# All tasks of a three-layer attention kernel placed anew among the sixteen steps of a slot

## The chip, the cores and the metric

The kernel runs on one core of a Trainium2 chip. The metric is the device time of one execution in microseconds (us). Engines are named as in the profile: PE (matrix products) with its weight loads PEld, DVE (vector), ACT (scalar), POOL (gpsimd) and SP (the queue that issues the transfers).

## The reference

Sixteen sequences of 256 rows by 256 features pass through three attention layers, 16 heads of 16 features each:

```python
def mha(x, kv, Wq, Wk, Wv, mask, causal):
    Q, K, V = (einsum of x, kv, kv with Wq, Wk, Wv) * mask
    energy = Q @ K.T                                   # per head
    lengths = sum(energy[:, :, 0, :] != 0, -1)         # from the first row of each head
    energy = where(cols >= lengths, -inf, energy)      # and the causal triangle in layer 0
    return softmax(energy / 4) @ V * mask

x1 = layernorm(x + mha(x, x, ..., mask0, causal=True))           # layer 0
x2 = layernorm(x1 + mha(x1, context, ..., mask1, causal=False))  # layer 1
z  = (relu(x2 @ fc1.T + b1) * mask0) @ fc2.T + b2                # feed-forward, part of layer 1
x3 = layernorm(x2 + z * mask0)
a  = attention(x3, context, key_value_mask) @ Wo.T + bo          # layer 2
y  = layernorm(x3 + a)
```

## The kernel before, in words

**Units and slots.** One sequence in one layer is a unit. There are 48, in rounds of 12: four sequences in layer 0, the same four in layer 1, then in layer 2. The program runs 51 slots of 16 steps each, and every engine runs the same list of tasks, leaving out those it has no part in (`slot_tasks` makes the list, `run` walks it). Each engine takes its own instructions strictly in that order, and the engines are held together by semaphores alone. In slot s four to five units are under way at once:

- since 0 (unit s): queries and keys are projected (`q_a`, `q_b`, `k_a`, `k_b`: two halves each), then values (`v_a`, `v_b`). ACT copies q and k out of PSUM as a high part, POOL makes the low part (`low_part`), and SP gathers all parts in a stack tile (`make_stack`): eight transfers of 128 KB and one row of biases. In layers 0 and 1 that row is `len_bias`: PE multiplies the first query with the keys (`e0`), DVE counts what isn't zero (`count`).
- since 1: one `maxima` a step: PE makes the scores of one head in a bank `mb` of two, DVE reduces it to row maxima.
- since 2 and 3: `max_T` turns the maxima (PE, ACT, then a transfer by SP), four steps later `scores` makes the scores again in a bank `eb` of two, ACT takes the exponentials, and `values` multiplies four heads at a time. Then `take_o`, `o_T`, `divide`, `residual`, `norm`, `scaled`, `x_T` (in layer 2 also `z_T`, `wo_a`, `wo_b`) finish the unit. `norm` ends in a root on POOL, and `scaled` waits for it.
- since 4, in layer 1: `fc1_a`, `fc1_b`, `fc2_a`, `fc2_b`, `ffn_residual`, `ffn_norm`, `ffn_scaled`, `ffn_T`. In layer 0: `row_mask`, `mask_row`.

**What sets the order.** The table `TASKS` gives for every step its tasks, for each how many slots ago its unit began (`since`) and for which layers it holds. In a step come first `maxima`, then `scores`, then perhaps `values`, then the table's tasks in its order.

**Who waits for whom.** `maxima` of head n on PE waits until DVE has reduced head n-2 (`mb_free`). The first `maxima` of a slot waits for all nine transfers of its stack (`stack_ready`). `max_T` waits for the last reduction of the slot before, and in layer 0 for two more small DVE instructions. `fc2_a` waits for ACT's relu of `fc1_b`; `ffn_T` and `x_T` wait for DVE's `ffn_scaled` and `scaled`; `row_mask` waits for the gain and bias that POOL applies after `scaled` (`gained`). Small products share three banks `pj` in turn.

**Kinds of slot.** Slots 8 to 11 of a round carry feed-forward work and project the units of layer 2: the prediction calls these 16 slots (8 to 11, 20 to 23, 32 to 35, 44 to 47) heavy. The other 28 of slots 4 to 47 are light: remainders 0 to 3 (slots 12 to 15, 24 to 27, 36 to 39) project layer 0, remainders 4 to 7 (slots 4 to 7, 16 to 19, 28 to 31, 40 to 43) project layer 1.

```python
                    if h == 0:
                        pe.wait_ge(stack_ready[u % STACKS], 16 * STACK_DMAS * (u // STACKS + 1))
                    if n >= 2:
                        pe.wait_ge(mb_free, n - 1)
```

## Time and profile before

| what | value |
|---|---|
| median of 3 runs | 1177.16 us (1175.89 to 1180.21) |
| the profiled execution itself | 1177.39 us |
| its span, from first to last instruction | 1175.0 us |
| PE busy | 1059.5 us (90%) |
| DVE busy | 860.9 us (73%) |
| ACT busy | 700.2 us (60%) |
| POOL busy | 433.7 us (37%) |
| chain that ended last | PE 50%, DVE 29%, DVE's queue 8% |

The span is 2.4 us shorter than the execution that it belongs to. Busy PE time is modelled: matmuls overlap, so an instruction's length in a row reaches into the next one, and what PE really spends on a group is read from the start of one group to the start of the next. The page's line of PEclk shows in which slices the clock was not at its upper level. A slot begins with the first `mb` matmul of its unit; in the trace slot 21 runs from 482.30 to 507.35 us, slots 24 to 27 from 558.84 to 645.94, slot 29 from 666.88 to 688.15.

### The profile page before, as it was taken

Reading aid. Unit: us, or ns where it says so; the run is one execution under the profiler, and the core shown is the slowest. Engines: PE = TensorE matmul, PEld = TensorE weight load, DVE = VectorE, ACT = ScalarE, POOL = GpSimd, SP = SyncE. Lnnn points to the kernel's source line nnn. Section 1 sums busy time; section 2 is a strip of 40 time slices with the busy share of each in tenths; the row PEclk is TensorE's granted clock in tenths of the full one; section 3 lists DMA queues with packets and bytes.
Section 4 is the critical chain, followed back from the end, with each engine's and each line's share of the span. In section 5 each row is a group of like instructions: output and inputs, shape, how many; then the busy total and the mean of one; then the engine's idle time right before and its main releaser. Section 6 shows DMA issues by size and latency. Waiting matters only on the chain.

```text
span 1175.0 us, 26240 instructions
## 1 busy us (share of the span) xinstructions
PE 1059.5 (90%) x10112; PEld 752.0 (64%) x10112; DVE 860.9 (73%) x1948; ACT 700.2 (60%) x1400; POOL 433.7 (37%) x377
## 2 busy tenths in 40 slices
PE   3889999999999999999999999998999999998985
PEld 2567756666677766666677766665667775665642
DVE  2767886777777877776878778777777787777652
ACT  2346665666656666666665656656666565665553
POOL 3124444334233434443333434334323343444322
PEclk7799999999999999999999989999999998999998
DMA  7753332224434323233445333223444432323200
GB/s 151 160 87 52 62 58 38 38 46 82 84 81 86 63 38 56 37 52 59 83 86 88 57 60 51 38 37 55 86 79 92 78 53 38 55 42 51 38 20 18
DMA packets 82370, 74.50 MB, mean 63 GB/s; under 512 B 11668, under 2 KB 82116, under 8 KB 82116
## 3 DMA queue, kind: packets, MB, share of 16 engines
q1 hardware_dynamic: 82248, 72.83, 34.6%
q8 instruction: 81, 1.33, 0.6%
q14 instruction: 41, 0.34, 0.1%
HBM read 17.54 MB, written 4.20 MB: 19 GB/s over the span
## 4 chain that ended last, share of the span: by engine, by line
PE 50%; DVE 29%; DVEq 8%; issue 4%; DMA 4%; ACT 3%; SPq 1%; POOL 1%; ACTq 1%; POOLq 0%
PE pj L540 12%; DVE rowmax L949 11%; PE po L697 8%; DVEq L879 6%; PE pj L548 6%; PE mb L649 5%; PE eb L681 4%; PE pj L707 4%; DVE xn L1015 3%; DMA stack<-len_bias 3%; DVE y L977 2%; DVE keep L912 2%; DVE stats L985 2%; DVE blockmax L946 2%; ACT probs L812 1%
## 5 line engine op out<-in xcount | busy, mean ns | idle before, releaser
L812 ACT ACTIVATE probs<-eb 128x512 f32<-128x512 f32 (+1 forms) x768 | 418.7, 563 | 328.8 <-PE eb L681 185.6
L949 DVE TENSOR_REDUCE rowmax<-mb 128x2 f16<-128x512 f32 x512 | 338.7, 691 | 104.6 <-PE mb L649 94.5
L649 PE MATMUL mb<-stack 65*128 65x256 f16 x1024 | 200.8, 278 | 30.1 <-DVE rowmax L949 27.1
L681 PE MATMUL eb<-stack 66*128 66x256 f16 x1024 | 197.8, 275 | 5.4 <-DMA stack<-negmax 2.0
L445 POOL TENSOR_TENSOR hl<-qk,hl 128x512 f16<-128x512 f32 x96 | 113.7, 1184 | 237.1 <-ACTq L796 236.9
L697 PE MATMUL po<-probs,vt 128*32 128x256 f32 x3072 | 197.5, 376 | 1.0 <-ACT probs L812 1.0
L946 DVE TENSOR_REDUCE blockmax<-mb 128x3 f16<-128x384 f32 x256 | 138.0, 554 | 56.1 <-PE mb L646 51.5
L463 POOL TENSOR_TENSOR rstd<-var_eps,minus_half 128x2 f32<-128x2 f32 x64 | 44.9, 702 | 301.4 <-DVE var_eps L990 301.4
L649 PEld LDWEIGHTS mb<-stack 65*128 65x128 f16 x1024 | 84.0, 98 | 107.0 <-DVE rowmax L949 68.7
L697 PEld LDWEIGHTS po<-probs,vt 128*32 128x32 f32 x3072 | 81.4, 111 | 70.4 <-issue 29.9
L681 PEld LDWEIGHTS eb<-stack 66*128 66x128 f16 x1024 | 96.1, 99 | 27.3 <-ACT probs L812 10.7
L540 PE MATMUL pj<-xT,w_sb 128*128 128x256 f32 x384 | 99.1, 395 | 0.0
L475 POOL TENSOR_TENSOR x<-xn,rows_sb 128x512 f32<-128x512 f32 x48 | 61.1, 1272 | 51.6 <-DVEq L1019 51.6
L643 PE MATMUL mb<-stack 65*128 65x128 f16 x256 | 58.2, 227 | 22.7 <-DMA stack<-len_bias 15.1
L540 PEld LDWEIGHTS pj<-xT,w_sb 128*128 128x128 f32 x384 | 70.8, 198 | 9.7
L645 PE MATMUL mb<-stack 65*128 65x256 f16 x256 | 71.7, 280 | 0.0
L675 PE MATMUL eb<-stack 66*128 66x256 f16 x256 | 70.6, 276 | 0.4 <-ACT probs L812 0.4
L817 ACT COPY oT<-po 128x512 f32<-128x512 f32 x96 | 56.5, 588 | 19.4 <-PE po L697 19.4
L492 POOL TENSOR_TENSOR ctxm<-ctx_hl,mrow 128x1024 f16<-128x1024 f16 x16 | 34.2, 2138 | 85.9 <-ACTq L830 85.9
L1015 DVE TENSOR_SCALAR xn<-y,meanvar,rstd 128x256 f32<-128x256 f32 x128 | 59.9, 509 | 5.8 <-POOL rstd L463 5.8
L548 PE MATMUL pj<-x_hl,w_hl 128*128 128x256 f16 x384 | 56.9, 290 | 8.0 <-DVE w_hl L1042 8.0
L482 POOL TENSOR_TENSOR x<-x,rows_sb 128x512 f32<-128x512 f32 x48 | 61.5, 1282 | 6.9
(105 smaller groups left out, 1872.2 us busy)
## 6 DMA issues: line engine op xcount, KB each, us to landing
stack<-hl SPq DMA_DIRECT2D x384, 128.0 KB, 4.2
stage<-in_xT SPq DMA_DIRECT2D x16, 256.0 KB, 3.4
x<-in_x SPq DMA_DIRECT2D x16, 256.0 KB, 2.9
stage<-in_ctxT SPq DMA_DIRECT2D x16, 256.0 KB, 3.4
out_y<-xn SPq DMA_DIRECT2D x16, 256.0 KB, 2.2
rows_sb<-in_rows SPq DMA_DIRECT2D x1, 1408.0 KB, 8.2
w_sb<-in_weights SPq DMA_DIRECT2D x1, 1280.0 KB, 11.5
stack<-negmax SPq DMA_DIRECT2D x48, 8.0 KB, 1.8
```

The costliest lines, as they stand in the source:

```text
L445: pool.tensor_tensor(hl[u % 2][:, side, 1], qk[u % 2][:, side], hl[u % 2][:, side, 0], ALU.subtract).then_inc(lo_ready, 1)
L540: mm = pe.matmul(dst, lhs(k), rhs(k), start=(k == 0), stop=(k == KT - 1))
L548: mm = pe.matmul(dst, lhs(a, k), rhs(b, k), start=(n == 0), stop=(n == len(order_of_parts) - 1))
L645: pe.matmul(dst[:, P:3 * P], st[rws, 0, h, P:SEQ], st[rws, 1, h, :], start=True, stop=False)
L649: mm = pe.matmul(dst[:, t * SEQ:(t + 1) * SEQ], st[rws, 0, h, t * P:(t + 1) * P], st[rws, 1, h, :], start=True, stop=True)
L675: pe.matmul(dst[:, 0:SEQ], st[:, 1, h, 0:P], st[:, 0, h, :], start=True, stop=False)
L681: mm = pe.matmul(dst[:, t * SEQ:(t + 1) * SEQ], st[:, 1, h, t * P:(t + 1) * P], st[:, 0, h, :], start=True, stop=True)
L697: mm = pe.matmul(po[VW * j:VW * (j + 1), g % 2, lo:SEQ], vt[u % VTILES][:, t, HG * g + j, :], pr[:, j, t * SEQ:t * SEQ + SEQ - lo], start= ...
L812: act.activation(probs[g % 2][:, h % HG, 0:cols_used], eb[n % 2][:, 0:cols_used], ACT.Exp, scale=SCALE).then_inc(probs_ready, 1)
L946: dve.tensor_reduce(blocks[:, h, :], src[:, 0:3 * P].rearrange("p (b t) -> p b t", b=3), AX_X, ALU.max).then_inc(mb_free, 1)
L949: dve.tensor_reduce(most[:, :, h], src[:].rearrange("p (t k) -> p t k", t=ST), AX_X, ALU.max).then_inc(mb_free, 1)
L1015: a = dve.tensor_scalar(xn[:, t, :], y[:, t, :], meanvar[:, t, 0:1], rstd[:, t:t + 1], ALU.subtract, ALU.mult)
```

## The change

The table is written anew. Every engine runs the same instructions; only their order changes, and with it which of the three `pj` banks a small product gets. Two of its lines, the step in which the heavy slots' feed-forward stood and the step to which the layer-2 queries moved:

```diff
-    7: [("residual", 3, (1,)), ("k_b", 0, (1,)), ("q_a", 0, (2,)), ("q_b", 0, (2,)), ("k_b", 0, (0,)),
-        ("residual", 3, (0,))],
...
-    14: [("v_a", 0, (0,)), ("fc1_a", 3, (1,)), ("fc1_b", 3, (1,))],
...
+    9: [("q_a", 0, (2,)), ("norm", 3, (1,)), ("residual", 3, (0,))],
+    10: [("q_b", 0, (2,)), ("z_T", 3, (2,)), ("e0", 0, (0,)), ("count", 0, (0,))],
```

In words, by step: layer-2 queries go from step 7 to 9 and 10, layer-2 keys from 2 and 3 to 4 and 6; `fc1` goes from step 14 to steps 0 and 1 of the next slot, right before `fc2` in steps 2 and 3 (before: 0 and 1); `ffn_scaled` goes from 4 to 6, `ffn_T` from 6 to 8; `scaled` and `x_T` of layer 1 go from 10 and 12 to 12 and 14, those of layer 0 from 10 and 13 to 14 and step 1 of the next slot; layer-0 `o_T` and `divide` go from 6 to 8, layer-0 `norm` from 8 to 12; for layer 0 keys go from 6 and 7 to 7 and 8, `count` from 11 to 10; for layer 1 keys go from 5 and 7 to 7 and 8, `e0` from 9 to 11 with `count` in 11 as before. `row_mask` goes from step 0 to 1. A file line less stands above the engines' code, so line numbers after the change are one lower.

PE in heavy slot 21, from the queries of layer 2 on (`xT1,w_sb`: the queries; `mb`, `eb`: `maxima` and `scores` of a step; `po`: `values`; `w_hl,ctx_hl1`: half of v; `ident,xn`: `x_T`). Before:

```order
L540 MATMUL pj1<-xT1,w_sb 128x256 x4
L649 MATMUL mb0<-stack2 128x256 x2
L681 MATMUL eb0<-stack1 128x256 x2
L649 MATMUL mb1<-stack2 128x256 x2
L681 MATMUL eb1<-stack1 128x256 x2
L697 MATMUL po<-probs0,vt3 32x256 x8
L548 MATMUL pj2<-w_hl,ctx_hl1 128x256 x6
L649 MATMUL mb0<-stack2 128x256 x2
L681 MATMUL eb0<-stack1 128x256 x2
L548 MATMUL pj2<-w_hl,ctx_hl1 128x256 x6
L649 MATMUL mb1<-stack2 128x256 x2
L681 MATMUL eb1<-stack1 128x256 x2
```

After those twelve rows, eleven more stand before the next slot's first row, `mb0<-stack0`: four `mb` and `eb` pairs, `x_T`, one `values` and the four matmuls of `fc1`. After the change, from the queries' second half:

```order
L539 MATMUL pj1<-xT1,w_sb 128x256 x2
L648 MATMUL mb1<-stack2 128x256 x2
L680 MATMUL eb1<-stack1 128x256 x2
L648 MATMUL mb0<-stack2 128x256 x2
L680 MATMUL eb0<-stack1 128x256 x2
L648 MATMUL mb1<-stack2 128x256 x2
L680 MATMUL eb1<-stack1 128x256 x2
L696 MATMUL po<-probs1,vt3 32x256 x8
L648 MATMUL mb0<-stack2 128x256 x2
L680 MATMUL eb0<-stack1 128x256 x2
L574 MATMUL pj2<-ident,xn 128x128 x4
L547 MATMUL pj0<-w_hl,ctx_hl1 128x256 x6
```

Then come one more pair and the other half of v, and the next slot begins: five pairs, one `values`, `x_T` and v are left behind the queries, where there were eight pairs, two `values`, v, `x_T` and `fc1`.

PE at the feed-forward's first product, around the start of slot 21 (`xT1,w_sb` is `fc1` here, `w_sb,hT` is `fc2`). Before:

```order
L540 MATMUL pj0<-xT1,w_sb 128x256 x4
L649 MATMUL mb1<-stack1 128x256 x2
L681 MATMUL eb1<-stack0 128x256 x2
L649 MATMUL mb0<-stack2 128x256 x2
L681 MATMUL eb0<-stack0 128x256 x2
L661 MATMUL pj1<-ident16,rowmax1 16x128 x2
L540 MATMUL pj2<-w_sb,hT 128x256 x2
```

After:

```order
L660 MATMUL pj0<-ident16,rowmax1 16x128 x2
L539 MATMUL pj1<-xT1,w_sb 128x256 x2
L648 MATMUL mb1<-stack2 128x256 x2
L680 MATMUL eb1<-stack0 128x256 x2
L696 MATMUL po<-probs0,vt2 32x256 x8
L539 MATMUL pj1<-xT1,w_sb 128x256 x2
L648 MATMUL mb0<-stack2 128x256 x2
L680 MATMUL eb0<-stack0 128x256 x2
L539 MATMUL pj2<-w_sb,hT 128x256 x2
```

Between `fc1` and `fc2` stood two pairs and `max_T`; now one pair stands there.

DVE at the end of a light slot that projects layer 1, slot 17 (`rowmax<-mb`: the reductions; `nonzero` to `len_bias`: `count`; `stats` to `var_eps`: `norm`; `xn`: `scaled`; `vt1<-pj`: `keep_T` of the next slot). Before:

```order
L1015 TENSOR_SCALAR xn<-y,meanvar,rstd 128x256 x2
L949 TENSOR_REDUCE rowmax0<-mb1 128x2
L908 TENSOR_SCALAR nonzero<-pj2 16x256
L910 TENSOR_REDUCE length<-nonzero 16x1
L912 TENSOR_SCALAR keep<-iota,length 16x256
L913 TENSOR_SCALAR len_bias1<-iota,length 16x256
L949 TENSOR_REDUCE rowmax0<-mb0 128x2
L949 TENSOR_REDUCE rowmax0<-mb1 128x2
L949 TENSOR_REDUCE rowmax0<-mb0 128x2
L949 TENSOR_REDUCE rowmax0<-mb1 128x2
L949 TENSOR_REDUCE rowmax1<-mb0 128x2
L919 COPY vt1<-pj0 128x32
```

After:

```order
L909 TENSOR_REDUCE length<-nonzero 16x1
L911 TENSOR_SCALAR keep<-iota,length 16x256
L912 TENSOR_SCALAR len_bias1<-iota,length 16x256
L948 TENSOR_REDUCE rowmax0<-mb0 128x2
L984 BN_STATS stats<-y 128x6 x2
L987 BN_AGGR meanvar<-stats 128x2 x2
L989 TENSOR_SCALAR var_eps<-meanvar 128x2
L948 TENSOR_REDUCE rowmax0<-mb1 128x2
L948 TENSOR_REDUCE rowmax0<-mb0 128x2
L1014 TENSOR_SCALAR xn<-y,meanvar,rstd 128x256 x2
L948 TENSOR_REDUCE rowmax0<-mb1 128x2
L948 TENSOR_REDUCE rowmax1<-mb0 128x2
```

`norm` and `scaled` of layer 0 now stand between `count` and the slot's last reduction, for which the next slot's `max_T` waits.

## Rows read from the trace of the kernel before

**Rows 1.** The page, part 1: busy time, share of the span, instructions

```profile
PE 1059.5 (90%) x10112; PEld 752.0 (64%) x10112; DVE 860.9 (73%) x1948; ACT 700.2 (60%) x1400; POOL 433.7 (37%) x377
```

**Rows 2.** Windows of slots: stretch, length, busy per engine, clock, DMA share, GB/s

```profile
558.84:645.94 87.10, 84.06 (x912) 62.03 (x913) 68.10 (x156) 53.88 (x105) 30.66 (x28) 1.00 0.47 87
93.46:178.96 85.50, 80.45 (x840) 59.05 (x838) 69.36 (x165) 54.68 (x112) 36.13 (x28) 1.00 0.32 58
734.48:836.33 101.85, 92.81 (x780) 64.31 (x778) 75.86 (x167) 64.71 (x133) 40.37 (x37) 0.98 0.30 48
786.18:811.25 25.07, 22.91 (x196) 15.60 (x194) 18.85 (x43) 16.15 (x34) 11.04 (x11) 1.00 0.34 54
759.77:786.18 26.41, 24.25 (x197) 17.14 (x194) 19.61 (x43) 16.14 (x34) 11.03 (x11) 0.94 0.27 42
```

**Rows 3.** Timeline of PE, heavy slot 21: start, length, what [idle before, releaser]

```profile
482.30 0.38 PE L649 MATMUL mb<-stack 65*128 65x256 f16 x2
...
492.89 0.66 PE L575 MATMUL pj<-ident,xn 128*128 128x128 f32 x4 [0.93 <-DVE xn L1015]
...
494.75 1.97 PE L540 MATMUL pj<-xT,w_sb 128*128 128x256 f32 x8
...
497.61 1.07 PE L697 MATMUL po<-probs,vt 128*32 128x256 f32 x16
...
505.18 1.89 PE L540 MATMUL pj<-xT,w_sb 128*128 128x256 f32 x8
506.91 0.38 PE L649 MATMUL mb<-stack 65*128 65x256 f16 x2
...
507.35 0.38 PE L649 MATMUL mb<-stack 65*128 65x256 f16 x2
```

**Rows 4.** Timeline of SP, the same slot: last five transfers of the stack

```profile
498.46 2.48 SPq L365 DMA_DIRECT2D stack<-hl  x4
500.99 0.60 SPq L373 DMA_DIRECT2D stack<-key_bias  x1
```

**Rows 5.** Line L373 alone: from issue to landing, all 16 of them

```profile
DMA to landing us min/median/max: 3.5/3.9/5.1
```

**Rows 6.** Timeline of ACT behind `fc1`, end of the same slot

```profile
507.11 0.84 ACT L842 ACTIVATE hT<-pj,cols_sb 128x256 f32<-128x256 f32 x2 [1.13 <-PE pj L540]
```

**Rows 7.** Timeline of DVE, the same heavy slot

```profile
486.91 0.88 DVE L977 SCALAR_TENSOR_TENSOR y<-pj,mask,x 128x256 f32<-128x256 f32 x2 [1.58 <-PE pj L540]
...
491.28 1.56 DVE L1015 TENSOR_SCALAR xn<-y,meanvar,rstd 128x256 f32<-128x256 f32 x2 [0.29 <-POOL rstd L463]
...
495.03 0.36 DVE L964 RECIPROCAL rden<-pj 128x16 f32<-128x16 f32 x2
...
496.31 0.70 DVE L949 TENSOR_REDUCE rowmax<-mb 128x2 f16<-128x512 f32 x1
```

**Rows 8.** Timeline of PE, light slot 29: `max_T` and `o_T`

```profile
667.53 0.28 PE L661 MATMUL pj<-ident,rowmax 128*16 128x128 f16 x2
...
675.40 1.04 PE L707 MATMUL pj<-ident,oT 128*128 128x128 f32 x8
```

**Rows 9.** Timeline of DVE, light slot 29, from `divide`'s end on

```profile
677.66 0.70 DVE L949 TENSOR_REDUCE rowmax<-mb 128x2 f16<-128x512 f32 x1
...
679.06 0.69 DVE L949 TENSOR_REDUCE rowmax<-mb 128x2 f16<-128x512 f32 x1
...
681.06 1.29 DVE L949 TENSOR_REDUCE rowmax<-mb 128x2 f16<-128x512 f32 x2
682.26 0.73 DVE L1015 TENSOR_SCALAR xn<-y,meanvar,rstd 128x256 f32<-128x256 f32 x2
...
683.74 0.40 DVE L908 TENSOR_SCALAR nonzero<-pj 16x256 f32<-16x256 f32 x1
...
686.14 3.13 DVE L949 TENSOR_REDUCE rowmax<-mb 128x2 f16<-128x512 f32 x5
```

**Rows 10.** Line L912 (`keep`, part of `count`): durations ns min/median/max

```profile
L912 DVE TENSOR_SCALAR keep<-iota,length x32: 340/916/1324, 16.6 to 1009.3; 16x256 f32<-16x256 f32 x32
```

More of the change, by code:

```diff
@@ L89 @@
-    11: [("take_v", 0, (1,)), ("e0", 0, (0,)), ("count", 0, (0, 1))],
-    12: [("x_T", 3, (1,))],
-    13: [("norm", 3, (2,)), ("keep_T", 0, (0,)), ("take_o0", 2, ANY), ("split_context", 2, (0,)),
-        ("x_T", 3, (0,))],
-    14: [("v_a", 0, (0,)), ("fc1_a", 3, (1,)), ("fc1_b", 3, (1,))],
-    15: [("v_b", 0, (0,)), ("scaled", 3, (2,))],
+    0: [("max_T", 2, ANY), ("keep_T", 1, (1,)), ("fc1_a", 4, (1,)), ("take_v", 1, (2,))],
+    1: [("fc1_b", 4, (1,)), ("x_T", 4, (0,)), ("row_mask", 4, (0,)), ("key_on", 0, (2,))],
@@ new lines @@
+    2: [("fc2_a", 4, (1,))],
+    3: [("fc2_b", 4, (1,)), ("ffn_residual", 4, (1,))],
+    4: [("keep_T", 1, (0,)), ("mask_row", 4, (0,)), ("q_a", 0, (0, 1)), ("k_a", 0, (2,)), ("ffn_norm", 4, (1,)),
+        ("split_x", -1, (0,))],
+    5: [("last_values", 3, ANY), ("take_o1", 3, ANY), ("mask0", 2, (0,))],
+    6: [("q_b", 0, (0, 1)), ("k_b", 0, (2,)), ("o_T", 3, (1, 2)), ("ffn_scaled", 4, (1,)), ("divide", 3, (1, 2))],
+    7: [("k_a", 0, (0, 1)), ("q0", 0, (0, 1))],
+    8: [("k_b", 0, (0, 1)), ("ffn_T", 4, (1,)), ("o_T", 3, (0,)), ("divide", 3, (0,)), ("residual", 3, (1,))],
@@ L95 @@
+    15: [("v_b", 0, (0, 2)), ("scaled", 3, (2,)), ("take_v", 0, (0,))],
 }
```

16 lines of the change are left out of this document (5 added, 11 removed).

## The prediction

> **What bounds the kernel now.** I read the page's busy line first, then windows of whole slots, then the timelines of one heavy and one light slot. PE is busy in 90% of the span and DVE in 73% [rows 1], so neither is a bound by its sum alone: PE stands still because its strict order makes it wait for DVE, ACT or a transfer. The windows say where [rows 2]: four light slots that project layer 0 take 87.10 us with PE busy 84.06, so 3.04 idle; four that project layer 1 take 85.50 with 5.05 idle; a heavy slot takes 25.07 with PE busy 22.91. The heavy ones are the dear ones, and there a step with much DVE work is what PE waits for: in slot 21 it stands 0.93 us before `ffn_T` because `ffn_scaled` isn't done [rows 3].
>
> There is a second limit that no wait of a heavy slot shows, because it is just met. The next slot's first `maxima` needs the whole stack. In slot 21 the queries end at 494.75 + 1.97 = 496.72 [rows 3]. SP issues their four transfers from 498.46 and the bias row at 500.99 [rows 4]; that lands 3.9 later [rows 5], at 504.89. So a stack is ready 8.17 us after the queries' last matmul, and the slot that needs it begins at 507.35 [rows 3], 2.46 us later. That slack is all there is.
>
> **The heavy slots: the queries end late.** The change moves the queries from step 7 to 9 and 10. Before them now stand, in addition: `fc1`, 506.91 - 505.18 = 1.73; one `values`, 1.07, with the two changes of tile around it 1.10; and three pairs of `maxima` and `scores`, each 507.35 - 506.91 = 0.44, so 1.32 [rows 3]. The queries ended 496.72 - 482.30 = 14.42 after the slot's start. In that stand waits: about 1.1 from start to start at `ffn_T` (0.93 of it shown as idle) and some 0.6 in pieces of 0.3 before `max_T` and a `scores`, which my reading of the same timeline gives as an estimate; they come from DVE's backlog in steps 3 to 6 and from the slot before, and go. Without waits the queries now end at 14.42 + 4.15 - 1.7 = 16.87.
>
> Two waits are new on this way. `fc2_a` follows `fc1_b` after a single pair. ACT starts the relu 0.20 after PE has gone on to its next group and takes 0.84, until 507.95 [rows 3, 6]; with 0.05 of signal that is 1.09 behind `fc1`, of which a pair hides 0.44: 0.65. Before, the rest of a slot's start hid it. The second is `maxima` of step 9. From `ffn_residual` to `ffn_scaled` DVE took 491.28 - 486.91 = 4.37 [rows 7]; it starts about 0.2 after `fc2_b`. In step 6 now `ffn_scaled` (0.73 where POOL is idle, as in [rows 9]; 1.56 beside POOL [rows 7]) and `divide` (496.31 - 495.03 = 1.28 [rows 7]) follow each other, and the reduction of step 7, 0.70, comes behind both; PE needs it in step 9. That is 0.2 + 4.37 + 0.86 + 1.38 + 0.70 = 7.5 us, less 0.4 for POOL's root that two reductions now cover: 7.1. PE meanwhile has five pairs (2.2), both halves of the keys (1.3), `values` (1.1), `o_T` (0.9) and `ffn_T` (0.5), each an estimate from starts in the same timeline, 6.0 to 6.2. I take 0.85. So the queries end at 16.87 + 1.50 = 18.37, the stack lands at 26.54, and the slot takes that instead of 25.07: +1.47. PE's work behind the queries doesn't fill the 8.17: now 507.35 - 496.72 = 10.63 stand there with waits, and less `fc1`, a `values` and three pairs 6.5 stay, so PE would idle about 2 us before each next slot. Sixteen heavy slots: +23.5.
>
> Bounds of this term: with no new wait and the shortest landing (3.5 [rows 5]) 16.87 + 7.77 = 24.64, a gain of 0.4 a slot, 7 in all; with `ffn_scaled` beside POOL and the longest landing (5.1), 16.87 + 2.35 + 9.37 = 28.6, a loss of 56. I stay with 1.47, nearest to the medians.
>
> **The light slots that project layer 0.** `o_T` now has half of q between itself and the oT copy that it waits for, `count` moves ahead, and the split of the next x comes two steps earlier, so SP is free sooner. Here DVE has 68.10 of 87.10 to do and doesn't lead [rows 2]. I count the whole 3.04 us of PE idle as gone: three such groups, -9.1. At least none of it goes; at most some 4 (modelled ends hide a little idle): 0 to -12.
>
> **The light slots that project layer 1.** Here two limits change places. Now `x_T` and `count` hold PE up. In the new order `o_T` stands in step 8 and DVE has everything from `divide` to `scaled` behind it, and the next `max_T` needs the reduction behind `scaled`. This is a circle: PE from `max_T` to `o_T`, then DVE to the last reduction. PE's part is now 675.40 + 1.04 - 667.53 = 8.91 [rows 8]; two more pairs (0.51 each with layer-0 scores), half of the keys (0.66) and `x_T` (0.45) come in, estimates from starts in the same timeline, so 11.04. DVE's part: from `o_T`'s end to the end of `divide`, 677.66 - 676.44 = 1.22; a reduction and `residual`, 679.06 - 677.66 = 1.40; `norm`, 681.06 - 679.06 less a reduction, 1.40; `scaled`, 0.73 and its drain, 0.87; `count`, 686.14 - 683.74 = 2.40; five more reductions, 3.13, and the last with its signal 0.75 [rows 9]. In `count`, `keep` takes 0.34 at best, 1.23 here [rows 10]; here POOL runs its gain beside it, and in the new order POOL is idle then, so I take 1.51. The sum is 10.28, the circle 21.32, against 688.15 - 666.88 = 21.27 for this slot. So nothing, though DVE's waits in the middle go; the other three of the group come out between -1.2 and +0.5, as POOL's gain of `scaled` now ends just before `row_mask` needs it. I take -0.5 a group, four groups: -2. Bounds: -5.05 a group if PE never waits, +2 if `row_mask` waits 0.5 in each.
>
> The Trainium skill ("SBUF — State Buffer", section "Who interferes with whom") has DVE and GpSimd take a shared pair of ports in turn, each blocking the other; by that `count` is short once POOL is idle, and the circle is 21.32. If the 1.23 had another cause, it would be 22.2, and the four groups would lose up to 14 us more.
>
> Fill and drain carry the same chains in the same succession; I take 0 for them, give or take 2.
>
> **The sum.** +23.5 - 9.1 - 2 = +12.4 on the profiled execution's own 1177.39 (0.2 above the median of the runs): 1189.8, so 1190.
>
> **Rivals.**
>
> *Faster: the light slots give back more than the heavy ones cost.* If DVE's work is spread well enough that PE never waits in light slots, they give 3.04 x 3 + 5.05 x 4 = 29.3; with half of the new waits in heavy slots (+0.7 each, 11) that is -18: 1159. For it: DVE is busy only 69.36 of 85.50 there [rows 2]. Against: the circle above. It decides from the point where a round's light slots give more than its heavy ones cost, 5.9 us.
>
> *No change.* The gains of all light slots and the heavy slots' loss cancel: the new waits in steps 2 and 9 come to half, the heavy slots lose 0.7 each, 11, the light ones give 11: 1177. For it: PE's work sum per slot hardly moves. Against: the 8.17 is fixed.
>
> *Slower still: the clock.* PE would now stand about 2 us before each slot behind a heavy one. In the trace the clock fell within slots where PE waited often: slot 33 ran at 0.94 of the upper level and took 26.41 against 25.07 at 1.00, 1.34 more [rows 2]. If twelve of the sixteen starts pay that, 1190 + 16 = 1206. Against: a fall during the wait for the stack costs nothing until PE has work again. The Trainium skill ("TensorE: Matmul & The Clock Gate", section "HAM oscillation — how this bites in real kernels") tells of a kernel whose waits for a transfer between bursts brought PE back at half clock each time; that speaks for this rival, and the trace agrees only in part, since most heavy slots with 0.93 of wait kept the upper level.
>
> **How the numbers follow.** The forecast has 0.48 (1183 to 1200 by itself), no change 0.22, faster 0.16, slower still 0.14. What a measurement tells apart from no change is 0.5%, 5.9 us, so 1171 to 1183 is same. Slower: 0.48 + 0.14 = 0.62; same 0.22; faster 0.16. The range leaves out the outer half of the faster case and the far end of the clock case: 1165 to 1207.
>
> **What would show it.** In the profile after, heavy slots of 26 to 27 us in which PE's (or its weight loads') idle before the first `mb` matmul ends on a transfer of the stack, key_bias or hl, about 2 us, sixteen times; 0.65 us at the `fc2` product on ACT's hT; a wait of `mb` on the reduction once behind `ffn_T`; no wait at `ffn_T` and `x_T`. Light slots of 83 to 85 us for four in the first kind, and in the second PE waiting at `max_T` or step 4 for a reduction. The prediction is wrong if the heavy slots stay at 25 us: then the queries end earlier than 18 us into the slot, and DVE wasn't late; or if light slots fall below 20 us, and the circle wasn't one.

## The result and the profile after

The changed kernel takes 1227.74 us (median of 4 runs, 1222.79 to 1232.70) against 1176.70 for the kernel before in the same set: 1.0454 times as long, 95% interval 1.0404 to 1.0503. The forecast was 1190, with 1207 as its upper end. The direction was right and the size was not. The profiled execution took 1222.79 us, 45.4 more than the 1177.39 of the one before; all differences of the traces below are against that.

Measured from each slot's first `maxima` to the next one's in both traces, the 44 slots from 4 to 47 changed so:

| slots | before | after | measured | forecast |
|---|---|---|---|---|
| 16 heavy | 411.1 | 444.7 | +33.6 | +23.5 |
| 12 light, project layer 0 | 261.8 | 255.9 | -5.9 | -9.1 |
| 16 light, project layer 1 | 351.3 | 370.2 | +18.9 | -2 |
| fill and drain | | | -1.2 | 0 |

The page's busy line and the engines' shares of its chain of waits, which answer to [rows 1]:

```profile
PE 1078.7 (88%) x10112; PEld 753.1 (62%) x10112; DVE 838.9 (69%) x1948; ACT 716.7 (59%) x1400; POOL 429.6 (35%) x377
...
PE 53%; DVE 18%; DMA 10%; DVEq 5%; ACT 4%; SPq 4%; issue 3%; ACTq 1%; POOL 0%; POOLq 0%
```

DVE is busy 22 us less than before, at the same instructions, and its share of the chain fell from 29% to 18%. Transfers are now 10% of the chain. What PE waited for, over the whole span (us in total, times, longest):

```profile
PE mb L648 <- DVE rowmax L948: 36.7, 47, 1.5
PE mb L648 <- DMA stack<-key_bias: 16.4, 10, 2.3
PE mb L648 <- DMA stack<-len_bias: 14.7, 15, 1.8
...
PE pj L539 <- ACT hT L841: 7.8, 16, 0.5
PE pj L539 <- ACT zT_sb L847: 7.7, 7, 1.6
```

The second row is the forecast wait of heavy slots for the stack: ten times on PE, and twelve (19.8 us) on its weight loads, where sixteen were forecast. The fourth is the forecast wait at `fc2`, sixteen times. Two rows were not forecast. By the third, a slot that follows a light one of the second kind (those that project layer 1) waits for the row that `count` makes, fifteen times. By the fifth, `wo_a` waits for ACT's copy of z: `z_T` went from step 8 to 10 and `wo_a` only from 10 to 11. It costs 1.55 in the last heavy slot of each group; before the change that wait stood once, 0.7 long. Heavy slot 21 in PE's timeline, with the rows that answer to [rows 3]:

```profile
503.43 1.13 PE L539 MATMUL pj<-w_sb,hT 128*128 128x256 f32 x4 [0.49 <-ACT hT L841]
...
511.36 0.63 PE L574 MATMUL pj<-ident,xn 128*128 128x128 f32 x4
512.82 0.39 PE L648 MATMUL mb<-stack 65*128 65x256 f16 x2 [0.83 <-DVE rowmax L948]
...
515.77 1.03 PE L539 MATMUL pj<-xT,w_sb 128*128 128x256 f32 x4
518.08 0.39 PE L648 MATMUL mb<-stack 65*128 65x256 f16 x2 [0.85 <-DVE rowmax L948]
...
524.96 0.28 PE L648 MATMUL mb<-stack 65*128 65x256 f16 x1 [1.58 <-DMA stack<-key_bias]
```

The queries end at 515.77 + 1.03 = 516.80, 18.68 us after the slot's start at 498.12 (forecast 18.37), and the next slot begins 8.16 behind them (forecast 8.17). The wait before `ffn_T` [rows 3] is gone from the idle column. The heavy mechanism is there row by row. Light slot 40 ends so, on PE, SP and DVE:

```profile
987.43 0.39 PE L648 MATMUL mb<-stack 65*128 65x256 f16 x2 [1.06 <-DMA stack<-len_bias]
```

```profile
977.89 4.55 SPq L364 DMA_DIRECT2D stack<-hl  x5
983.26 0.55 SPq L369 DMA_DIRECT2D stack<-len_bias  x1
```

```profile
982.63 0.34 DVE L911 TENSOR_SCALAR keep<-iota,length 16x256 f32<-16x256 f32 x1
982.90 0.33 DVE L912 TENSOR_SCALAR len_bias<-iota,length 16x256 f16<-16x256 f32 x1
```

The q and k parts are issued by 982.44, but `count` ends at 983.23, and its row lands 4.1 us later; the slot's own work was done 1.06 before that. Windows of whole slots (columns as in [rows 2]): heavy slot 21, three heavy ones of the last round, four light ones of each kind:

```profile
498.12:524.96 26.84, 22.92 (x195) 15.56 (x195) 19.27 (x42) 16.31 (x33) 10.99 (x11) 1.00 0.27 40
1054.38:1135.37 80.99, 68.98 (x585) 46.90 (x585) 57.21 (x125) 49.70 (x102) 35.63 (x33) 1.00 0.27 41
581.85:667.79 85.94, 83.23 (x907) 60.64 (x907) 61.84 (x152) 55.02 (x103) 27.39 (x25) 1.00 0.56 88
91.97:184.50 92.53, 85.38 (x837) 60.38 (x837) 70.48 (x168) 56.25 (x111) 35.25 (x29) 0.94 0.37 53
```

The last row is the forecast's worst miss: 92.53 against 85.50 in [rows 2], and its clock column says 0.94, where it said 1.00. At least two causes are mixed in it, a lower clock and longer slots, and the experiments have to part them.

### The profile page after: what moved, and what is told of

Same layout as the page of the kernel before. It is cut to its first block, busy times and chain, and to the rows that moved or that the text cites. A ratio compares the mean times of both kernels' runs of the same rounds, so it can differ in the third digit from the quotient of the medians.

```text
span 1220.5 us, 26240 instructions
## 1 busy us (share of the span) xinstructions
PE 1078.7 (88%) x10112; PEld 753.1 (62%) x10112; DVE 838.9 (69%) x1948; ACT 716.7 (59%) x1400; POOL 429.6 (35%) x377
## 4 chain that ended last, share of the span: by engine, by line
PE 53%; DVE 18%; DMA 10%; DVEq 5%; ACT 4%; SPq 4%; issue 3%; ACTq 1%; POOL 0%; POOLq 0%
PE pj L539 14%; PE po L696 9%; DVE rowmax L948 7%; PE pj L547 6%; PE mb L648 5%; PE eb L680 5%; DMA stack<-len_bias 5%; DVEq L878 4%; DMA stack<-key_bias 3%; SPq L364 3%; PE pj L706 2%; DMA stack<-negmax 2%; DVE y L976 2%; PE mb L644 2%; PE eb L674 2%
## 5 line engine op out<-in xcount | busy, mean ns | idle before, releaser
L811 ACT ACTIVATE probs<-eb 128x512 f32<-128x512 f32 (+1 forms) x768 | 424.4, 562 | 334.4 <-PE eb L680 214.3
L948 DVE TENSOR_REDUCE rowmax<-mb 128x2 f16<-128x512 f32 x512 | 342.5, 693 | 180.3 <-PE mb L648 170.7
L648 PE MATMUL mb<-stack 65*128 65x256 f16 x1024 | 204.3, 282 | 68.6 <-DVE rowmax L948 36.7
L696 PE MATMUL po<-probs,vt 128*32 128x256 f32 x3072 | 200.9, 381 | 1.0 <-ACT probs L811 1.0
L648 PEld LDWEIGHTS mb<-stack 65*128 65x128 f16 x1024 | 84.1, 100 | 158.3 <-DVE rowmax L948 74.9
L444 POOL TENSOR_TENSOR hl<-qk,hl 128x512 f16<-128x512 f32 x96 | 111.1, 1157 | 188.4 <-ACTq L795 188.2
L539 PE MATMUL pj<-xT,w_sb 128*128 128x256 f32 x384 | 111.5, 415 | 0.0
L644 PE MATMUL mb<-stack 65*128 65x256 f16 x256 | 71.9, 281 | 0.0
L822 ACT ACTIVATE xT<-pj,cols_sb 128x256 f32<-128x256 f32 x96 | 49.0, 565 | 25.9 <-PE pj L574 25.9
L642 PEld LDWEIGHTS mb<-stack 65*128 65x128 f16 x256 | 25.2, 98 | 53.8 <-DVE blockmax L945 17.5
```

What stands on the lines that cost most here:

```text
L444: pool.tensor_tensor(hl[u % 2][:, side, 1], qk[u % 2][:, side], hl[u % 2][:, side, 0], ALU.subtract).then_inc(lo_ready, 1)
L539: mm = pe.matmul(dst, lhs(k), rhs(k), start=(k == 0), stop=(k == KT - 1))
L642: pe.matmul(dst[:, 0:P], st[rws, 0, h, 0:P], st[rws, 1, h, 0:P], start=True, stop=False)
L644: pe.matmul(dst[:, P:3 * P], st[rws, 0, h, P:SEQ], st[rws, 1, h, :], start=True, stop=False)
L648: mm = pe.matmul(dst[:, t * SEQ:(t + 1) * SEQ], st[rws, 0, h, t * P:(t + 1) * P], st[rws, 1, h, :], start=True, stop=True)
L696: mm = pe.matmul(po[VW * j:VW * (j + 1), g % 2, lo:SEQ], vt[u % VTILES][:, t, HG * g + j, :], pr[:, j, t * SEQ:t * SEQ + SEQ - lo], start= ...
```

## The experiments

S, L, C, K and F in the expectations are names of theories, each told where it first stands. All ratios are to the kernel before on the same chip, where it took 1168 to 1176 us.

### When does a heavy slot end

The changed kernel, with `fc1` one slot earlier:

```diff
-    0: [..., ("fc1_a", 4, (1,)), ("take_v", 1, (2,))],
-    1: [("fc1_b", 4, (1,)), ("x_T", 4, (0,)), ...],
+    15: [..., ("take_v", 0, (0,)), ("fc1_a", 3, (1,)), ("fc1_b", 3, (1,))],
```

> The changed kernel, with fc1 of layer 1 moved from steps 0 and 1 to the end of step 15 of the slot before. Theory S (a heavy slot lasts until its queries' end plus the 8.2 us to the landed stack): the queries lose fc1 (1.7 us) and the wait of 0.65 at fc2 before them, so they end near 16.3 us into the slot instead of 18.7, the stack is ready at 24.5, and the slot falls from 26.9 to about 25.0, where PE's own work and its other waits (22.9 + 2.1) end it. Twelve heavy slots give 1.9 each, the last of each group about 2, the light slot that takes fc1 in loses up to 1.7: about -28, so 1200 us (1190 to 1208). Rival D (DVE's chain from divide to the reductions sets the heavy slot): the waits on the reductions take over, the slots stay at 26 to 27 and the time at 1218 to 1228.

1190.17 us, 1.0185 (1.0108 to 1.0263), so some 32 us of the change's 51 are gone ((1.0454 - 1.0185) x 1176.7). Three heavy slots in a row, to be held against 80.99 above:

```profile
747.27:820.71 73.44, 67.50 (x586) 46.66 (x584) 57.28 (x125) 48.89 (x100) 34.03 (x31) 1.00 0.30 48
```

S holds: a heavy slot ahead of the last of its group, where it meets no clock fall, went from 26.9 to between 24.2 and 24.7, below the 25.0 expected. Rival D fell: the slots got shorter while the waits on reductions stayed as they were (37.7 us after 36.7). The sixteen light slots that project layer 1 sum to 378.3 after 370.2, as the last of each group now takes `fc1` in. The opposite direction, in the kernel before:

```diff
-    7: [("residual", 3, (1,)), ("k_b", 0, (1,)), ("q_a", 0, (2,)), ("q_b", 0, (2,)), ...
+    9: [("v_a", 0, (2,)), ("e0", 0, (1,)), ("q_a", 0, (2,))],
+    10: [("q_b", 0, (2,)), ("v_b", 0, (2,)), ...
```

> The kernel before, with nothing but the queries of layer 2 moved from step 7 to steps 9 and 10; the feed-forward chain on DVE stays where it was. Theory S: between the old and the new place stand three pairs (1.3), one values (1.1) and v_a (0.8), so the queries end near 17.6 us into the heavy slot instead of 14.4, the stack is ready at 25.8, and a heavy slot gains 0.75: sixteen give +12, so 1189 us (1184 to 1198). Rival D (it is the place of the feed-forward chain on DVE, not the queries' end): 1175 to 1180.

1254.55 us, 1.0715 (1.0631 to 1.0799): S again, but at seven times the price expected. Two things had been left out. Without the queries' products in step 7, PE waits for reductions before steps 8 and 9 (0.3 and 1.3 in slot 32), so the queries ended at 19.55, not 17.6. And fourteen of the sixteen heavy slots now met a fall of the clock, three of the light slots behind them too (24.7 to 27.1 us against 21.6 to 21.9):

```profile
779.80:807.52 27.72, 23.11 (x198) 15.71 (x195) 20.29 (x44) 16.25 (x34) 10.97 (x10) 1.00 0.25 39
836.90:867.55 30.65, 26.04 (x196) 17.08 (x194) 19.98 (x43) 16.23 (x34) 11.03 (x10) 0.89 0.29 44
```

The two experiments with the two kernels give one line. Heavy slots at the upper clock, from PE's timelines:

| kernel | queries end, us into the slot | next slot, behind them | slot |
|---|---|---|---|
| before | 14.42 | 10.63 | 25.06 |
| changed, `fc1` early | 16.01 | 8.19 | 24.20 |
| changed | 18.68 | 8.16 | 26.84 |
| changed, last of a group | 19.07 | 8.45 | 27.52 |
| before, queries late | 19.55 | 8.18 | 27.72 |

Where the queries end 16 us into the slot or later, the slot is their end plus 8.2 to 8.5 (8.2 to 8.9 over all sixteen heavy slots of the changed kernel). Before the change that limit was not reached. In the fourth row, slot 47, it is only nearly the limit: the stack landed 27.2 us into the slot, 3.9 behind the issue of its last row, and PE came 0.3 later, held up by the 1.55 at `wo_a`. The last kernel of this line takes the heavy slots' new order with `fc1` early into the kernel before:

```diff
+    9: [("q_a", 0, (2,)), ("norm", 3, (1,)), ("e0", 0, (1,))],
+    15: [..., ("fc1_a", 3, (1,)), ("fc1_b", 3, (1,))],
```

> The kernel before, with the tasks of heavy slots at their new places but fc1 at the end of the slot before, as in the first experiment. Theory S: the queries end 16.0 us into the slot and the next begins 8.2 to 8.4 behind, so a heavy slot takes 24.3 instead of 25.05 and the last of each group 25.4 instead of 25.1; light slots as before: 4 x (3 x 0.75 - 0.3) = -8 us, 0.990 to 0.996 of before. Rival: the waits of 1.5 and 1.0 for reductions inside these slots bring the clock down more often than the 0.9 at ffn_T did, which costs 4 to 10: 0.998 to 1.005.

1174.26 us, 0.9987 (0.9958 to 1.0016): no difference. That is the rival's range, but not for the rival's reason: the heavy slots did give 13 us (398.2 against 411.1), with fewer clock falls in them than before. The last light slot of each group, which takes `fc1` in at its end, gave back 1.1 each at the upper clock (23.2 against 22.1). In the trace the light slots of both kinds take 6 us more together, so some 6 of the 13 are left; over all runs the medians differ by 1.5.

### The parts of the change alone

Each takes the tasks of one kind of slot to their new steps in the kernel before, as in these lines of the first:

```diff
-    11: [("take_v", 0, (1,)), ("e0", 0, (0,)), ("count", 0, (0, 1))],
+    10: [..., ("e0", 0, (0,)), ("v_a", 0, (1,)), ("scaled", 3, (0,)), ("count", 0, (0,)), ("v_b", 0, (1,))],
+    11: [("take_v", 0, (1,)), ("wo_a", 3, (2,)), ("count", 0, (1,))],
```

> The kernel before, with only the tasks of light slots that project layer 0 at their new places (projections, count and values of layer 0, the output tasks of layer 2, the splits). The comparison of the traces gives -5.9 us for these slots. Theory: it is their own gain (no wait for DVE at the next slot's start, o_T no longer behind the copy of oT), so this kernel is 0.995 of before (0.990 to 0.999). Rival: the gain is left over from the heavy slots, whose wait for the stack lets DVE catch up before the first light slot; then alone it gives nothing, 0.999 to 1.004.

> The kernel before, with only the tasks of light slots that project layer 1 at their new places (projections and count of layer 1, the steps after attention of layer 0). Theory C: the circle from max_T over o_T, divide, norm and scaled back to max_T is longer than before, since its part on PE holds a wait of 0.3 to 0.5 for the maxima that come back by transfer before the first scores; 21.8 to 22.4 a slot at the upper clock instead of 21.4 on average, +10 us, and some clock falls more, +3 to +9: 1.011 to 1.016 of before. Rival P (the prediction's step: these slots keep their time, and what they lost came from the clock falls that heavy slots trigger): 0.998 to 1.004.

> The kernel before, with only the tasks of heavy slots at their new places (projections of layer 2, the steps after attention and the feed-forward of layer 1). Theory S: the queries end 18.7 us into the slot and the next slot begins 8.2 to 8.4 us behind them: heavy slots of 26.9 to 27.8 against 25.05, +28 to +34: 1.024 to 1.030 of before; with the other two kernels of this set the sum comes to the change's 1.045 within 0.006. Rival: the parts lengthen each other (the heavy slots' waits come from DVE's work that light slots leave behind), and alone this gives under +15, below 1.013.

Measured: 1.0085 (1.0052 to 1.0118), 1.0319 (1.0271 to 1.0368) and 1.0282 (1.0228 to 1.0335). The heavy part lies in its expected range, with +38 us in its own 16 slots. The first part is slower, outside both ranges: its first three slots do fall (20.3, 21.4 and 21.8 against 21.6, 21.8 and 22.1), but the fourth of a group takes 22.5 instead of 21.2 at the upper clock: there the old `scaled` and the new `count` of layer 0 share step 10, and the waits on reductions of layer 0 (5.9 us before, none over 1.1) double:

```profile
PE mb L640 <- DVE blockmax L943: 13.0, 11, 2.1
```

Its clock is 0.955 over the span, against 0.966. The second part alone costs 37 us, twice what its slots lost inside the change. The three sum to 6.9%, the whole is 4.5%: they lean on each other, so no part's price can be read off by itself.

### The light slots that project layer 1

Theory L, the landing of the row that `count` makes, in the changed kernel:

```diff
+    9: [("q_a", 0, (2,)), ("e0", 0, (1,)), ("residual", 3, (0,)), ("count", 0, (1,)), ("norm", 3, (1,))],
-    11: [("e0", 0, (1,)), ("wo_a", 3, (2,)), ("count", 0, (1,))],
+    11: [("wo_a", 3, (2,))],
```

> The changed kernel, with e0 and count of layer 1 moved from step 11 to step 9. Theory L (in light slots that project layer 1 the next slot's first maxima waits for the length bias row, which lands 4.1 us after count): 1 to 1.5 us earlier count takes away the waits on that row before 14 of the 16 slots behind such a slot, 14.7 us in all in the trace, and with them part of the clock falls behind them: 1213 us (1204 to 1219). Rival C (the circle of the prediction: max_T to o_T on PE, divide to the last reduction on DVE): DVE has the same work in the same circle, so the wait moves to a reduction and the time stays within 1223 to 1231.

1237.95 us, 1.0588 (1.0508 to 1.0668), slower. PE's waits, after the change's 14.7 and 36.7:

```profile
PE mb L648 <- DVE rowmax L948: 56.7, 53, 2.7
```

Of line 648's waits for `len_bias` 0.2 us are left, and 20 us more of waits on reductions stand in their place. Part of it is the edit's own doing: in the last slot of each group `norm` of layer 1 now stands behind `count`, and those waits reach 2.7. So L is not the cause by itself. Both edits together:

> Both edits in the changed kernel: fc1 of layer 1 at the end of the slot before, e0 and count of layer 1 in step 9. If the two waits are separate, the gains add: about 1227 - 28 - 14 = 1185 us (1174 to 1195), with fewer stretches at the lower clock than the changed kernel's 65 us after the fill. If both only uncover DVE, it stays over 1210.

1198.05 us, 1.0248 (1.0175 to 1.0322): `fc1` early keeps its gain, `count` early loses again. Theory C, the circle of the prediction, cut by taking the steps after attention of layer 0 back, first alone, then with `count` early as well:

```diff
+    6: [..., ("o_T", 3, (0, 1, 2)), ("divide", 3, (0,)), ...],
+    8: [..., ("norm", 3, (0,)), ...],
+    10: [..., ("scaled", 3, (0,)), ...],
```

> The changed kernel, with the steps after attention of layer 0 (o_T, divide, residual, norm, scaled) back at their old steps 6 to 10; the projections of layer 1 stay where the change put them. Theory of two limits in these slots: the circle on DVE is cut, but e0 and count stay in step 11 and the length bias row lands 5.8 us behind e0, so the wait for it stays (1 us or more before each next slot), and a slot falls only from 21.8 to about 21.4 and from 22.4 to 21.9: 1.036 to 1.042 of before, against the change's 1.045. Rival C alone (the circle is all): the slots come to 21.0 to 21.3 as in the kernel before, with fewer clock falls: 1.025 to 1.033. Rival 0: neither, 1.043 to 1.050.

> The same, with e0 and count of layer 1 in step 9 besides. Theory of two limits: only now are both gone; light slots that project layer 1 take 20.9 to 21.4 as in the kernel before, no wait for the length bias row or for the reduction of step 12, and the clock falls there go too: 1.024 to 1.032 of before. If these slots stay at 21.8 or more, the cause is a third one, and the waits of this trace name it.

1.0443 (1.0400 to 1.0487) and 1.0690 (1.0644 to 1.0735). The first can't be told from the change, the second is much slower. Four slots of the first, and what PE waited for in the first two of them:

```profile
96.45:185.75 89.30, 82.09 (x839) 58.60 (x836) 71.33 (x166) 55.61 (x111) 32.31 (x26) 0.98 0.37 55
```

```profile
PE mb L646 <- DVE rowmax L946: 2.2, 2, 1.3
PE mb L640 <- DVE blockmax L943: 1.3, 2, 0.9
```

With the circle cut, `maxima` waits for reductions in the middle of the slot instead, behind `norm` and behind `count`, and these two slots take 22.20 and 22.51 where the changed kernel took 22.41 and 22.17. Neither L nor C is the cause alone, and both edits at once are worse than neither. That left F: PE's own products and DVE's long tasks no longer stand beside each other. To see it without the clock, it had to be held up first.

### The clock

In the changed kernel six matmuls stand ahead of the wait for the stack (which now comes behind the one for `mb_free`), and PE does them while it would wait:

```diff
                     if h == 0:
+                        if layer_of(u):
+                            for _ in range(6):
+                                pe.matmul(dst[:, 0:SEQ], ident16[:], causal[:].rearrange("p a s -> p (a s)"),
+                                          start=True, stop=True)
                         pe.wait_ge(stack_ready[u % STACKS], 16 * STACK_DMAS * (u // STACKS + 1))
```

> The changed kernel, with six more matmuls of constants (128x128 by 256 columns, some 0.1 us each, their result overwritten) ahead of the wait for the stack at the start of each slot of layers 1 and 2: PE works through the first 0.7 us of a wait of 0.6 to 1.9. Theory K: the stretches at the lower clock begin 0.4 to 2.3 us into slots that started with such a wait, so fewer of them begin; low clock after the fill 65 to about 30 us, and the time falls by 8 to 14 to 1.033 to 1.038 of before. Rival: the falls don't hang on this wait but on those inside the slot, and the matmuls only add where there was no wait: 1.044 to 1.052.

1202.48 us, 1.0239 (1.0209 to 1.0270), 25 us less, by adding work. The expected 8 to 14 were too few. From slot 4 on the light slots of both kinds ran wholly at 1.00, and those that project layer 1 sum to 352.4 instead of 370.2. What falls are left lie in heavy slots, which gained nothing (444.0 after 444.7). What a fall looks like in the changed kernel, around a slot that begins at 690.86 after a wait of 1.84 (windows, 3.25, 10 and 4.4 us long):

```profile
688.00:691.25 3.25, 1.41 (x15) 0.90 (x13) 2.65 (x7) 1.64 (x4) 2.21 (x3) 1.00 0.03 2
691.40:701.40 10.00, 10.00 (x63) 7.03 (x60) 5.00 (x11) 3.93 (x9) 3.70 (x3) 0.50 0.08 29
701.60:706.00 4.40, 4.40 (x50) 3.60 (x50) 3.29 (x8) 3.35 (x7) 0.90 (x2) 1.00 0.00 0
```

PE is busy 1.41 of 3.25 us, then the clock is at its lower level (0.50, 1.2 GHz) for 10 us in which PE never stands still, then at the upper one again. The same in the kernel before, ahead of its own waits:

```diff
                 def ffn_T(u):
+                    dst = bank(u, "ffn_T")
+                    stay_busy(dst, 6)
                     pe.wait_ge(xn_pe, order.inner[u, True])
```

`stay_busy` is the loop shown above, with the count of its matmuls; `x_T` of layer 1 gets four in the same way.

> The kernel before, with matmuls of constants ahead of two waits for DVE in heavy slots (six ahead of ffn_T, which waits 0.9 there, and four ahead of x_T of layer 1; 128x128 by 256 columns, the result overwritten). Theory K (the clock falls behind PE's waits, and work in them keeps it up): six of the nine falls after the fill lie in heavy slots behind these two waits; without them 6 x 1.34 = 8 us less, 0.991 to 0.996 of before. Rival: the falls in the kernel before have nothing to do with these waits, and 32 x 5 matmuls of 0.1 us lie on PE's path: 1.000 to 1.010.

1165.51 us, 0.9928 (0.9889 to 0.9966): faster than both kernels. Span and mean granted clock of before, changed, changed with matmuls, before with matmuls:

```profile
core 0: 1175.0 us, clock 0.966
```

```profile
core 0: 1220.5 us, clock 0.954
```

```profile
core 0: 1200.1 us, clock 0.968
```

```profile
core 0: 1157.4 us, clock 0.979
```

With two levels, the time at the lower one is 2 x (1 - clock) x span: 80, 112, 77 and 49 us. In these four executions the matmuls take 35 and 31 us of it away. The clock differs from one execution to the next: before it lay at 0.957 to 0.979, changed at 0.942 to 0.954, changed with matmuls at 0.968 to 0.972 and before with matmuls at 0.966 to 0.986; from the medians the four times would be some 80, 129, 70 and 59 us. The matmuls also give a ruler on which few falls are left. They barely change a slot that meets none: slots 16, 40, 41 and 42 of the changed kernel take 22.28, 22.51, 21.82 and 21.74 without them and 21.93, 22.44, 22.00 and 21.89 with them. Four light slots of the second kind, and four heavy ones, of the kernel before with matmuls, and the same light slots of the changed one with matmuls:

```profile
92.88:178.38 85.50, 80.84 (x845) 59.49 (x842) 69.34 (x165) 54.62 (x112) 36.10 (x28) 1.00 0.33 58
724.34:824.84 100.50, 95.37 (x817) 66.23 (x814) 75.09 (x167) 64.68 (x133) 40.28 (x37) 1.00 0.29 49
```

```profile
92.58:180.93 88.35, 83.54 (x861) 59.74 (x861) 70.10 (x168) 56.06 (x112) 35.33 (x29) 1.00 0.38 56
```

So at the upper clock these light slots lose 2.85 in this group, and over all sixteen 352.4 - 344.9 = 7.5 (with one fall left in the second sum). The other 11 or so of their 18.9 are clock.

### Products and long tasks side by side

On this ruler, the changed kernel with layer 1's products back, and the kernel before with nothing but those products moved (with them go `take_v` and the mask row, so a little of DVE's work moves too):

```diff
+    2: [..., ("mask_row", 4, (0,)), ("q_a", 0, (1,))],
+    4: [("q_b", 0, (1,)), ...],
+    9: [..., ("e0", 0, (1,)), ("residual", 3, (0,))],
+    10: [..., ("v_a", 0, (1,)), ("count", 0, (0,)), ("v_b", 0, (1,))],
```

> The changed kernel with the six matmuls of constants ahead of each slot's wait for the stack (which keep the clock up in light slots), and the projections, e0, count and values of layer 1, with mask_row and row_mask, back at their old steps; the steps after attention of layer 0 stay new. Theory F (DVE holds every pair back by at most two steps, so PE must have products of its own to do just where DVE has a long task; the change took them apart): with the products back, the four light slots that project layer 1 sum to 85.5 to 86.5 instead of 88.1, 1.015 to 1.019 of before against 1.024 with the new places. Rival C (the place of the steps after attention on DVE is the cause): they stay at 87.5 to 89, 1.022 to 1.028.

> The kernel before with matmuls of constants ahead of ffn_T and x_T of layer 1 (0.993 of before), and nothing moved but the projections, e0, count and values of layer 1, mask_row and row_mask, to their new steps. Theory F: the four slots rise from 85.5 to 87.5 or more, 1.000 to 1.006 of before. Rival C: they stay below 86.3, 0.990 to 0.997. If this one and the last both stay slow, or both come fast, it is the two parts together and not one of them.

1.0662 (1.0620 to 1.0704) and 1.0158 (1.0115 to 1.0201). Slots 4 and 5 at the upper clock, in the order old products with old steps after attention, new with new, new products with old steps, old products with new steps:

```profile
92.88:135.04 42.16, 40.13 (x460) 31.02 (x458) 34.12 (x85) 26.35 (x57) 17.86 (x14) 1.00 0.34 65
```

```profile
92.58:136.54 43.96, 42.44 (x473) 31.91 (x473) 35.02 (x88) 27.57 (x57) 16.98 (x15) 1.00 0.38 62
```

```profile
92.78:137.34 44.56, 40.45 (x461) 30.81 (x459) 34.53 (x85) 26.39 (x57) 17.69 (x14) 1.00 0.39 61
```

```profile
92.23:139.13 46.90, 42.05 (x472) 32.45 (x473) 35.18 (x87) 27.33 (x57) 16.98 (x14) 1.00 0.34 58
```

Both were slow: "the two parts together", as the expectation allowed. Either half moved alone costs more than both, 2.4 and 4.7 against 1.8 in two slots. So F's forecast for the first of the two failed, and its forecast for the second held (its four slots sum to 90.17). DVE's busy time is the same within 1.1 us in all four; what differs is how long PE's `maxima` wait for reductions in these two slots, 2.0 us with both old and 0.6 with both new, but 3.5 in either mixture. New products with old steps, then old products with new steps:

```profile
PE mb L646 <- DVE blockmax L954: 1.9, 2, 1.0
PE mb L652 <- DVE rowmax L957: 1.6, 2, 1.3
```

```profile
PE mb L654 <- DVE rowmax L954: 2.0, 2, 1.3
PE mb L648 <- DVE blockmax L951: 1.5, 2, 1.1
```

`maxima` may run two heads ahead of the reductions, no more. That PE lacks products of its own just there is the reading that fits these rows; no run moves one product against one long task. The last test, `count` earlier with the clock held up and without the fault of the first try:

```diff
+    9: [("q_a", 0, (2,)), ("e0", 0, (1,)), ("norm", 3, (1,)), ("residual", 3, (0,))],
+    10: [("q_b", 0, (2,)), ("count", 0, (1,)), ("z_T", 3, (2,)), ...],
```

> The changed kernel with the six matmuls of constants ahead of the wait for the stack (1.024 of before), and e0 and count of layer 1 one or two steps earlier (9 and 10), behind the norm of layer 1, so that the slot that normalizes layer 1 doesn't pay for it as it did without the matmuls. With the clock held up this measures the length bias row alone. If that row's landing is what lengthens the light slots that project layer 1, four of them sum to 86.8 or less instead of 88.1, 1.015 to 1.020 of before. If it only stands beside the reductions, whose wait takes its place, they stay at 87.5 to 89, 1.021 to 1.030.

1.0300 (1.0257 to 1.0344); the four slots sum to 88.97, where the changed kernel with matmuls had 88.35. The wait for the row only stands beside those for reductions, which take its place.

### Putting the gains together

Three kernels: `fc1` early and matmuls, in the changed kernel; the heavy order with `fc1` early and matmuls in the kernel before; that with the first light kind's new order as well. The edit of the last two (the first has its matmuls in layers 1 and 2):

```diff
                     if h == 0:
+                        if layer_of(u) == 2:
+                            stay_busy(dst, 6)
                         pe.wait_ge(stack_ready[u % STACKS], 16 * STACK_DMAS * (u // STACKS + 1))
```

> The changed kernel with the same matmuls, and fc1 of layer 1 at the end of step 15 of the slot before, as in the first experiment. Theories S and K add: the heavy slots give 31 us (7.8 a group at the upper clock) less the 1.7 that each group's last light slot takes in, and the falls in light slots stay away: 1202 - 25 = 1177, 1.000 to 1.006 of before. Rival: with the heavy slots shorter the matmuls stand where no wait is left and the falls come back: 1.010 to 1.019, as with fc1 moved alone.

> The kernel before with the heavy slots' tasks at their new places, fc1 at the end of the slot before, and six matmuls of constants ahead of the wait for the stack in slots of layer 2. Theory S and K together: heavy slots of 24.3 and few clock falls (27 us at the lower clock without the matmuls, 10 to 17 with them, at 0.39 lost per us some 5 us): 0.990 to 0.995 of before. Rival: the waits inside the heavy slots (1.0 and 1.0 for reductions) bring the falls, which the added matmuls don't touch: 0.996 to 1.001.

> The same with the tasks of light slots that project layer 0 at their new places too (-2.2 us a group in the traces without falls, less the 0.8 that the last of these slots gave back when this was done alone): 4 us less than the kernel before this one in the set, 0.985 to 0.992. Rival: as when they were moved alone, the crowded last light slot brings clock falls: 0.995 to 1.005.

1.0112 (1.0074 to 1.0151), 1.0115 (1.0077 to 1.0153), 1.0193 (1.0143 to 1.0243). None beats the kernel before; the first lies in its rival's range, the other two above both of theirs. In the changed kernel the two edits give 3.4% together, where they gave 2.7% and 2.2% alone; in the kernel before the matmuls cost 1.3% on top of the new heavy order. With the queries early there is little wait left at the stack, and the matmuls stand on PE's path. They don't keep the falls away there either: in the second kernel's trace six heavy slots meet one, where without matmuls two do. Slot 33 of the first kernel, which took 24.40 without them:

```profile
774.42:799.22 24.80, 22.95 (x202) 16.16 (x200) 19.16 (x42) 16.41 (x35) 11.00 (x10) 1.00 0.30 45
```

The fastest kernel of the study stays the one before with matmuls ahead of `ffn_T` and `x_T`, 0.9928.

## Why the prediction was wrong, point by point

**Heavy slots, +23.5, measured +33.6.** Mechanism right, size too small. A heavy slot that isn't the last of its group takes 26.84 to 27.09 at the upper clock instead of 26.54 (once 27.51): the queries end 0.3 to 0.5 later, and the next slot begins 8.16 to 8.37 behind them (once 8.85). The last of each group is the term that is most mis-sized: 27.5 instead of 26.54. Its queries end at 19.07 and later, since `maxima` of step 9, priced at 0.85, waits 1.2 to 1.5 there, and the 1.55 at `wo_a`, which the working didn't have, holds PE up past the landing in slot 47. At the upper clock, four groups of 27.1 + 26.9 + 27.0 + 27.5 are 434, against 402.2 on the ruler: +32. The two kernels lose about alike to the clock here, some 11 and 9.

**Light slots that project layer 0, -9.1, measured -5.9.** The step "the whole 3.04 us of PE idle is gone" failed: the window has 2.71 us idle in a group (85.94 less 83.23) where [rows 2] has 3.04. What shortened this group is 0.83 us of busy PE less (84.06 to 83.23), since one `x_T` and one `keep_T` of layer 0 moved over its edge into the next group, whose loss they are part of.

**Light slots that project layer 1, -2, measured +18.9: the step that failed.** The working ended in "So nothing"; three things were wrong with that.
1. Clock falls, some 11 of the 18.9. The step priced these slots at 1.00, since they had no fall in the group I read. After the change the same four run at 0.94.
2. The circle wasn't the only limit. `e0` went from step 9 to 11, and I did not follow `count` to the transfer behind it and on to the first `maxima`, as I had followed the queries. The row lands 4.1 us behind `count` and ends fifteen waits, 14.7 us. Taking that wait away gained nothing in the last `count` experiment: it stands where reductions would be waited for.
3. The products of PE and the long tasks of DVE were counted in one circle, where they are held together pair by pair. The circle itself came out near: from `max_T` to `max_T` 21.80 in slot 41 (988.28 to 1010.08) against 21.32: PE's part, to the end of `o_T`, 11.60 (forecast 11.04), and DVE's 10.20 (forecast 10.28). What PE's part is over, 0.56 a slot, is about the size of the 7.5 in sixteen, but that it is the cause isn't shown: with this circle cut the slots were no shorter.

```profile
988.28 0.28 PE L660 MATMUL pj<-ident,rowmax 128*16 128x128 f16 x2 [0.17 <-DVE rowmax L953]
...
998.84 1.04 PE L706 MATMUL pj<-ident,oT 128*128 128x128 f32 x8
...
1009.25 0.39 PE L648 MATMUL mb<-stack 65*128 65x256 f16 x2 [0.63 <-DMA stack<-len_bias]
1010.08 0.28 PE L660 MATMUL pj<-ident,rowmax 128*16 128x128 f16 x2
```

One of its terms was right to the digit: `keep` inside `count`, forecast 0.34 with POOL idle beside it against a median of 0.916 in [rows 10].

```profile
L911 DVE TENSOR_SCALAR keep<-iota,length x32: 340/341/343, 18.7 to 1050.4; 16x256 f32<-16x256 f32 x32
```

All 32 of them now take it. The Trainium skill ("SBUF — State Buffer", section "Who interferes with whom") has DVE and GpSimd block each other at a shared pair of ports; the traces agree: before the change `keep` took 0.82 to 1.32 us in the twenty cases with a POOL instruction beside it and 0.34 in the other twelve. So the term of 0.9 in the forecast was real, but the slot didn't get shorter by it.

**The clock, a rival at 0.14.** Its place was wrong, and its size about right by luck. It was priced at +16 for heavy slots behind the stack's wait. The matmuls give 25 us back in the changed kernel and 8.5 in the one before, so some 17 of the 51 are put down to it, most of it in light slots. That is an estimate, as the matmuls stand at different waits in the two kernels and leave some falls in both. The Trainium skill ("TensorE: Matmul & The Clock Gate", section "HAM oscillation — how this bites in real kernels") tells of waits between bursts that bring the clock down; its section "A second HAM failure mode: psum-queue depth-cycling" has short idles between groups do the same. The runs show a trait of each: the waits ahead of falls in light slots are for a transfer, as in the first, and short, 0.5 to 1.8 us, as in the second.

**What stays open.** The four combinations show that PE's products and DVE's tasks can't be priced apart; that they must stand side by side is the reading that fits. Which single step of the new light order costs most was not found: of the steps that were moved back alone, `count` made it slower, without and with matmuls, the products made it slower, and the steps after attention made no difference.

**The other rivals.** "Faster" needed light slots without waits and fell with them; "no change" needed half the heavy waits and fell with the rows of slot 21.

## What to carry to other kernels

Follow a moved step to the last transfer behind it and to who waits for that, for every chain that it feeds: the same 8 us of landing that I had worked out for the queries stood, as 4, behind `count`. In a pipeline whose stages run two steps apart, spreading work evenly by sums is no aim: an engine's short products seem to pay where its partner's long tasks are, and here moving one of the two alone cost more than moving both. And price waits on TensorE twice, once for their length and once for the clock behind them; where such a wait can't go, matmuls that nobody needs, shorter than the wait, gave 0.7% in the kernel before and 2.1% in the changed one.

## What the runs showed of the hardware that I had not expected

How much of the time is clock, and how little waiting goes ahead of it. Of the eight light slots of the second kind with a clock column below 1.00 in the changed kernel's trace, seven begin behind a wait of 0.5 to 1.8 us for the length bias row; four others with such a wait kept 1.00. In the profiled executions the time at the lower level went from 80 to 112 us by the change, and from 80 to 49 by matmuls of constants in waits of up to 0.9 us. And whether a slot meets a fall is not fixed: the last light slots of two groups took 21.82 and 25.35 us in one trace.

A matmul that fills a wait is free only as long as the wait is there: with the queries early, the same six matmuls lengthened heavy slots without a fall by 0.4 to 0.6.
